# Loads of an attention and FFN block issued through two DMA queues instead of one

## What was changed

SP keeps x, ctx pieces 0 and 2, the scales of down, and the even weight pieces; ctx pieces 1 and 3 and the odd weight pieces are issued by ACT. ACT issues ctx 1 and 3 and loads 1 and 3 first of all, loads 5 and 7 between its ctx tiles, and each later odd load behind the cast of the piece eight before it. Both engines issue at the same time, each into a queue of its own. Slots, sizes, casts and matmuls stay as they are.

```diff
@@ block.sync
             sp.dma_start(x_row[:, :], x).then_inc(x_in, 16)
-            for s in range(CTX_SLOTS):
+            for s in range(0, CTX_SLOTS, 2):
                 sp.dma_start(stage[:, s, :].bitcast(F32), ctx_in[s]).then_inc(ctx_arrived[s], 16)
             sp.dma_start(down_row[:, :], down_s).then_inc(down_row_in, 16)
-            for p in range(PIECES):
+            for p in range(0, PIECES, 2):
                 slot, before = (p + CTX_SLOTS) % STAGE, p - STAGE
...
@@ block.scalar
+            def load(p):
+                slot = (p + CTX_SLOTS) % STAGE
+                if p >= STAGE:
+                    act.wait_ge(act_cast, p - STAGE + 1)
+                    act.wait_ge(dve_cast, p - STAGE + 1)
+                elif slot < CTX_SLOTS:
+                    act.wait_ge(q_ready, 2 * slot + 2)
+                act.dma_start(stage[:, slot, 0:piece_words(p)], piece_source(p)).then_inc(piece_in[p], 16)
+
+            def load_behind(p):
+                ahead = p + STAGE - 1
+                if ahead % 2 == 1 and ahead < PIECES:
+                    load(ahead)
+
+            for s in range(1, CTX_SLOTS, 2):
+                act.dma_start(stage[:, s, :].bitcast(F32), ctx_in[s]).then_inc(ctx_arrived[s], 16)
+            load(1)
+            load(3)
             act.wait_ge(x_in, 16)
...
             ctx_affine_tile(3)
 
+            load(5)
             act.wait_ge(a_turned, 1)
             nc.scalar.activation(aT[:, 0, :, :], turned_a, ACT.Identity, bias=C1).then_inc(aT_hi, 1)
             for k in range(4, KT):
                 ctx_affine_tile(k)
 
+            load(7)
             act.wait_ge(row_consts_ready, 1)
...
             cast(0)
             cast(1)
+            load_behind(1)
...
             for p in range(2, PIECES):
                 cast(p)
+                load_behind(p)
```

## The computation

```python
def fake_quant(x, scale, zp):                      # clip to 0..255
    q = jnp.clip(jnp.round(x / s + z), QMIN, QMAX)
    return (q - z) * s

# x: (2, 512, 1024), ctx_4096: (2, 1024, 1024), all float32
x = x + tanh(g_xattn[0]) * matmul(fake_quant(_layernorm(x)), fake_quant(ctx_4096))

# gate_t, up_t: (3584, 1024), down_t: (1024, 3584), int32 in {-1, 0, 1}
gate_out = layernorm(x) @ (gate_t * gate_s[:, None]).T
up_out   = layernorm(x) @ (up_t * up_s[:, None]).T
hidden   = silu(gate_out) * up_out
x = x + tanh(g_ffn[0]) * (hidden @ (down_t * down_s[:, None]).T)
```

## Baseline

| what | value |
|---|---|
| time, median of 3 runs | 158.12 us (157.73 to 159.07) |
| the profiled execution's own time | 157.55 us |
| its span (slowest core) | 155.8 us; all cores 153.8 to 155.8 |
| PE / DVE / ACT busy | 93.5 / 89.5 / 78.7 us |
| bytes moved, mean rate | 49.44 MB, 317 GB/s |
| the one load and store queue's packets, share of 16 engines' span | 94.8% |
| chain that ended last | DMA 61%, PE 15%, issue 11%, DVE 5%, ACT 5% |

### One profiled run, no edit

The page is one execution under the profiler, slowest core; times in us unless marked ns, Lnnn a source line. Parts: engine busy times, 40 slices in busy tenths (PEclk is TensorE's granted clock), DMA queues, the critical chain, the costliest instruction groups (busy, mean ns, idle before and its releaser), DMA issues.

```text
span 155.8 us, 2001 instructions; the slowest of 8 cores (153.8 to 155.8 us)
## 1 busy us (share of the span) xinstructions
PE 93.5 (60%) x672; PEld 62.5 (40%) x672; DVE 89.5 (57%) x205; ACT 78.7 (51%) x112; POOL 4.8 (3%) x9
## 2 busy tenths in 40 slices
PE   0000399117999997566467547744755486746673
PEld 0000234005788886454355336533521132323352
DVE  0467899889689967446565386373654213422261
ACT  3039997528067856455554375354645324242360
POOL 1002007100000000000000000000000000000000
PEclk9999999975599999999999999999999999999999
DMA  3999999999999999999999999999999999999962
GB/s 110 262 263 326 315 334 351 324 343 343 339 337 362 320 343 343 339 349 334 328 347 347 337 351 332 301 311 345 337 356 343 330 367 349 333 327 306 317 226 69
DMA packets 8075, 49.44 MB, mean 317 GB/s; under 512 B 897, under 2 KB 1409, under 8 KB 3074
## 3 DMA queue, kind: packets, MB, share of 16 engines
q1 hardware_dynamic: 8066, 49.32, 94.8%
HBM read 48.79 MB, written 0.52 MB: 317 GB/s over the span
## 4 chain that ended last, share of the span: by engine, by line
DMA 61%; PE 15%; issue 11%; DVE 5%; ACT 5%; POOL 1%; POOLq 0%; DVEq 0%
DMA stage<-in_gate_up 32%; DMA stage<-in_down 29%; PE ps L271 6%; PE ps L244 6%; ACT w L315 3%; PE ps L254 1%; PE ps L292 1%; DVE x_row L534 1%; DVE stats L395 1%; ACT a_q L330 1%; ACT aT L335 1%; PE ps L233 1%; DVE w L440 1%; DVE scaled L482 0%; ACT y_parts L351 0%
## 5 line engine op out<-in xcount | busy, mean ns | idle before, releaser
L315 ACT CAST w<-stage 128x1024 f16<-128x1024 int32 (+6 forms) x48 | 44.8, 937 | 46.8 <-DMA stage<-in_gate_up 22.9
L271 PE MATMUL ps<-xT,w 128*128 128x256 f16 x448 | 54.5, 281 | 20.3 <-ACT w L315 19.3
L440 DVE CAST w<-stage 128x1024 f16<-128x1024 int32 (+6 forms) x48 | 29.8, 625 | 49.9 <-DMA stage<-in_gate_up 24.1
L271 PEld LDWEIGHTS ps<-xT,w 128*128 128x128 f16 x448 | 43.9, 101 | 30.8 <-ACT w L315 12.4
L292 PE MATMUL ps<-w,hid 128*128 128x512 f16 (+2 forms) x168 | 27.1, 309 | 14.7 <-ACT w L315 14.4
L292 PEld LDWEIGHTS ps<-w,hid 128*128 128x128 f16 x168 | 13.0, 98 | 28.9 <-ACT w L315 20.9
L367 ACT ACTIVATE silu<-gate,gs_eff 128x128 f32<-128x128 f32 x28 | 9.7, 393 | 8.2 <-DVE gate L453 8.1
L299 ACT ACTIVATE stage<-stage,x_row,der 128x1024 f32<-128x1024 f32 x8 | 9.5, 1231 | 4.4 <-DMA stage<-in_ctx 4.2
L233 PE MATMUL ps<-ident,a_q 128*128 128x128 f16 x8 | 1.0, 308 | 16.8 <-ACT a_q L330 16.8
L453 DVE TENSOR_REDUCE gate<-ps 128x256 f32<-128x512 f32 x14 | 9.6, 685 | 1.6 <-PE ps L271 1.6
L453 DVE TENSOR_REDUCE up<-ps 128x256 f32<-128x512 f32 x14 | 9.6, 684 | 0.9 <-PE ps L271 0.6
(11 more groups left out here) (61 smaller groups left out, 35.9 us busy)
## 6 DMA issues: line engine op xcount, KB each, us to landing
stage<-in_gate_up SPq DMA_DIRECT2D x28, 1024.0 KB, 24.3
stage<-in_down SPq DMA_DIRECT2D x7, 1024.0 KB, 26.9
stage<-in_down SPq DMA_DIRECT2D x7, 768.0 KB, 23.6
stage<-in_ctx SPq DMA_DIRECT2D x4, 1024.0 KB, 13.6
stage<-in_down SPq DMA_DIRECT2D x2, 448.0 KB, 19.9
x_row<-in_x SPq DMA_DIRECT2D x1, 543.0 KB, 5.2
stage<-in_down SPq DMA_DIRECT2D x1, 320.0 KB, 18.0
stage<-in_down SPq DMA_DIRECT2D x1, 256.0 KB, 16.4
```

The costliest lines, as they stand in the source:

```text
L271: mm = pe.matmul(ps[:, bank + a, j * 2 * P:(j + 1) * 2 * P], weights[:, a, k, :], xT[:, k, :, :].rearrange("p m c -> p (m c)"), start=(k = ...
L315: nc.scalar.copy(w16[:, p % RING, 0:half], stage[:, (p + CTX_SLOTS) % STAGE, 0:half]).then_inc(act_cast, 1)
L440: V.tensor_copy(w16[:, p % RING, half:words], stage[:, (p + CTX_SLOTS) % STAGE, half:words]).then_inc(dve_cast, 1)
```

## Forecast, written ahead of the run

The prediction took the stream of loads, with DMA engines 99 to 100% busy, to bound the kernel. It summed 158.1 + 0.3 (bunched end) - 0.6 (closed gaps) = 157.8 us, range 154.8 to 161.0 us.

## Measured

The kernel now needs 0.99% more time.

The changed kernel took 159.5 us (median of 8 runs, 158.87 to 160.88) where the kernel before took 157.88 us (8 runs, 157.48 to 159.07): a ratio of 1.0099, 95% interval 1.0073 to 1.0125. A later set of runs of the same two kernels gave 1.0187 (1.0134 to 1.0239). So the loss is between 1 and 2%; the forecast was 157.8 us and a slight gain.

What follows compares the result with a forecast made beforehand.

Steps and rivals of the forecast that it cites:

- The rate stays near 340 GB/s: Middle of the kernel: full DMA engines keep the rate near 340 GB/s for some 40 of the 49.44 MB.
- The cross product is put 3 to 4 us later, and the backlog of loads absorbs that: Start: cross product 3 to 4 us later, off the path; a backlog of about 8 pieces absorbs 4 us.
- ACT's issues are off the path: Load issue on ACT: 22 issues cost some 8 to 14 us of an engine with 49% idle, off the path.
- If the queues share evenly, x ends after about 1.1 MB: Start: with ctx piece 1 beside it, x ends after about 1.1 MB instead of 0.54 MB, some 2 us later.
- Two queues may also close small gaps: 0 to -1.5 us: Load stream: two queues may close small gaps between transfers, 0 to -1.5 us, entered in the sum as -0.6 us.
- The last pieces land in pairs: 0 to +0.5 us: End: last pieces land in pairs, so final casts and matmuls may bunch, 0 to +0.5 us, in the sum +0.3 us.
- Pieces arrive out of order, slots come free late and the engines run dry: Late start not absorbed, engines dry for 3 to 4 us: about 161.5 us; slower by over 1% got 0.23.

## Looking back

### Why the prediction was wrong: the last pieces land in the wrong order

**The main cause.** With loads on two queues the pieces no longer land in the order in which they are consumed, and at the end of the kernel nothing hides that. The trace of the profiled execution and the runs named below show this; it doesn't account for the whole loss in every run (see what stays open). Before, a 768-column piece landed about every 2.4 us and was worked off before the next; the last matmuls took 1.7 us. With two queues PE found its last 72 matmuls, 6.07 us of work, all behind the landing of one late pair, and started on them at 149.02 us, so the slowest core ended at 157.8 instead of 155.8 us. The stream was not behind there: between 150 and 151 us the DMA share was 0.40, before 0.36. With only six loads of the tail given to ACT the kernel was 2.0% slower (161.35 against 158.25 us). With two queues for everything after the start it took 162.52 us (2.6% over the kernel before), and 158.69 us (0.3%) when just the last twelve pieces went back to one queue.

**"The rate stays near 340 GB/s": right.** The stretches from 60 to 120 us show 335 to 339 GB/s at a DMA share of 0.99 to 1.00, where 40-us stretches before showed 337 to 339. By the Trainium skill, "DMA: Bandwidth & Descriptors", section "Issuing engines are not separate DMA queues", loads issued by different engines run on the same 16 DMA engines, and all that is saved is issue time. The unchanged rate of this trace agrees.

**The cross product is put 3 to 4 us later, and the backlog of loads absorbs that: right in kind.** It was 5.1 us later. With the start alone on two queues it began at 25.10 us on one core (18.97 us before), and the kernel took 1.0021 of the time before (1.0002 to 1.0041).

**ACT's issues are off the path: nothing speaks against it.** With the middle alone on two queues ACT issued 16 loads, and the kernel took 1.0031 of the time before.

**"If the queues share evenly, x ends after about 1.1 MB": wrong.** Even shares were taken as shares of bytes. x (543 KB) and ctx piece 1 (1,024 KB) were issued within 0.01 us of each other on the two queues, and landed 8.5 and 8.7 us after issue (the profile's DMA issues of the changed kernel):

```profile
stage<-in_ctx ACTq DMA_DIRECT2D x1, 1024.0 KB, 8.7
x_row<-in_x SPq DMA_DIRECT2D x1, 543.0 KB, 8.5
```

Both consist of 128 rows, of 4,344 and of 8,192 bytes. They took turns row by row, as it looks, so the short rows had to wait for the long ones and x came only with all 1.57 MB. In the first 5 us SP's queue had started 85 packets with 0.37 MB and ACT's 75 packets with 0.61 MB: nearly equal in packets, not in bytes. The Trainium skill's "DMA: Bandwidth & Descriptors", section "Queues, rings and completion order", has each DMA engine go round its queues at packet granularity; these counts agree with it if a packet is one row, as the profile lists them, while that section calls 9 to 17 descriptors to a packet typical.

**"Two queues may also close small gaps: 0 to -1.5 us": wrong.** There was no gap to close from 40 to 120 us, at a DMA share of 0.99 to 1.00 before and after. This term, taken at -0.6 us, carried the sign of the forecast: without it the sum is a slight loss.

**"The last pieces land in pairs: 0 to +0.5 us": the step that failed.** The mechanism was named and mis-sized, and the prediction gives no working for its price. The slowest core's span grew by 2.0 us (155.8 to 157.8). Split at the last landing, 1.2 us of that are a longer tail (5.2 against 4.0 us) and 0.8 us a later last landing (152.6 against 151.8 us), which PE, at work without a gap since 149.02 us, did not wait for. What counts is the last big piece that the order holds back: behind it stand the 16 matmuls of its pair and the 56 of the six small pieces, 6.07 us in one run. Before, the same piece was cast 4.3 us earlier (143.82 against 148.13 us), PE worked off most of this while the next pieces came, and its last run was 1.72 us.

**"Pieces arrive out of order, slots come free late and the engines run dry" (the way named to the other side, 161.5 us): half right.** Out of order they do arrive, but the DMA engines never ran dry in the middle: their share stayed at 0.99 to 1.00 from 60 to 120 us, and the loss came from work left at the end. With the middle alone on two queues, odd pieces landing 15.0 us after issue and even ones 28.7 us, the kernel took 1.0031 of the time before.

**What stays open.** Start and middle cost 0.2% and 0.3% by themselves, and with both, but the tail on one queue, the kernel was 0.7% slower (159.29 us, 1.0040 to 1.0103). So putting the tail of the change in order takes back some 0.3 points of the 1.0% of one set, which is within the noise, or 1.2 points of the 1.9% of the other; that the tail is the larger part in every run isn't shown. The rest isn't explained either. In the profile of that kernel the tail was in order and the last weight landed 2.4 us later on the slowest core (154.2 against 151.8 us). Why the change measured 1.0% in one set and 1.9% in another isn't settled either. The time is that of the slowest core, and the cores differ more with two queues: in the first set's profile one core of the changed kernel started its last 72 matmuls at 145.73 us and had a span of 154.7 us, another at 149.02 us and 157.8 us.

### What to carry to other kernels

Here, with the DMA engines already busy all the time, a second queue added no rate; it only gave up the order of landing, and a consumer in fixed order then waited for the slower queue. Slots hid this in the middle of the kernel (0.3%), the tail didn't (2.0%): keep at least the last loads, in the order of use, on one queue. Price the end as the work that stands behind the last large landing, not as the work of the last small piece.

### What the runs showed of the hardware

- Two loads on two queues shared the DMA engines by row and not by byte: 543 KB in rows of 4,344 bytes and 1,024 KB in rows of 8,192 bytes, issued together, landed within 0.2 us of each other, and in the first 5 us the two queues had started 85 and 75 packets with 0.37 and 0.61 MB. This is one pair of sizes.
- A queue with little ahead of it overtook one with a backlog by far. Six tail loads on the emptier queue raised the landing time of 768 KB loads on the other from 23.6 to 30.9 us, while their own was 10.4 us.
- PE's granted clock had a mean of 0.83 and 0.91 in the stretches from 80 to 120 us of the changed kernel, so part of them ran at the lower of its two levels (1.2 of 2.4 GHz); in the kernel before it was 1.00 from 80 to 120 us. PE was busy 97.8 us instead of 93.5 us. Little of the loss can come from this: with the middle alone on two queues PE was busy 102.4 us and the kernel took 1.0031 of the time before, and during the last run of the changed kernel (149 to 155 us) the clock was 1.00.
